# Sorting offset maps to pixels: a transposition with a full permutation table in place of products with a zero-one table

## Chip, cores, metric
One core of one Trainium2 chip runs the whole kernel in one launch. The metric is device time of that core in microseconds, the median of several runs, beside one profiled execution.

## What is computed
The input x is 8 images of 128 channels and 64 by 64 pixels, float32. Layer 0 adds to x a deformable convolution of the group-normalised x; layer 1 adds a spectral convolution. All of the change lies in layer 0:

```python
om = _grouped_conv(x, offset_w, offset_b, DG)          # 54 maps: 36 offsets, 18 masks
off = om[:, :DG * 2 * KK].reshape(B, DG, KK, 2, Ho, Wo)
mask = jax.nn.sigmoid(om[:, DG * 2 * KK:]).reshape(B, DG, KK, Ho, Wo) * 2.0
py = off[:, :, :, 0] + (ky.reshape(KK, 1, 1) * DIL + grid_y[None, :, None])
px = off[:, :, :, 1] + (kx.reshape(KK, 1, 1) * DIL + grid_x[None, None, :])
val = _bilinear_gather(xg, py, px) * mask[:, :, None]
out = jnp.einsum('bgckhw,ogck->bohw', val, w)
```

Layer 1 is rfft2, a product with complex weights for 64 by 32 modes, and irfft2, and it needs the group statistics of layer 0's output over each image.

## The kernel before
Layer 0 takes the images one after another (b), each in 9 steps (t, 0 to 8) of eight rows. The order on every engine is written out by hand, with semaphores between the engines.

In a step TensorE (PE) first samples: `sample` (L650) multiplies patches of x with sampling weights `samp` and writes `v_ps`, four banks of PSUM; ScalarE (ACT, L324) copies the upper half and VectorE (DVE, L485) the lower half to `val`. Group g + 1 of a step may start when group g - 1 has been copied, as two groups of banks alternate. Then PE interleaves two things: `conv` (L711 to L715), nine taps with the convolution's weights into `conv_ps`, for the rows of the step before; and `turn_weights` (L696), which transposes the sampling weights `outer` of the next step, tap by tap, into `turn_ps`, from where ACT (L349) copies them to `samp`. DVE makes `outer` (L503 to L518) from the sorted maps `omt`, and adds the convolution's result to the band of x (L570).

The maps of image b + 1 are made while image b is worked on, in two quarters q. For q = 0 this is in step t = 0 (`first_step`, no `conv` there), for q = 1 in step t = 8 (`last_step`):

- `maps_tap` (L664) computes the offset convolution. Its output, 27 maps of one group and one row block in 32 partitions (5 are padding), lies with the maps on the partitions and the pixels along the row.
- `maps_bias` (ACT, L331) copies it with the bias to `om32[0]` and `om32[1]`, 128 by 512 each.
- `sort_half` (PE, L676) turns it so that the pixels are on the partitions and puts the 54 maps in the order in which the hats need them. For each 128 columns `a` (4 of them) and each m in 0, 1 there is one product: `om32[m]` as the stationary 128 by 128 tile, and `select`, 128 by 108, zeros and ones, as the moving one. Two halves i of four products go to `sort_ps[i]`, which are the banks `v_ps[0][1]` and `v_ps[1][1]` (the trace calls them v_ps).
- `maps_sorted` (ACT) reads them: L342 copies the offsets of one `a`, L343 takes the sigmoid of its masks, to `omt`.

In `first_step` both halves stand together at the end, behind the last two taps of `turn_weights`; the next thing on PE is `sample(b, 1)`, whose group g = 1 writes the banks of `sort_ps` and therefore waits for `maps_sorted` (`s_cp`, `s_sig`). In `last_step` the halves stand between `turn_weights` of taps 3, 4 and 5 and the rest of `conv`.

Images 1 to 7 get their maps in this way, so there are 7 first steps and 7 last steps with sorts. The maps of image 0 are made ahead of everything, both quarters (`maps`, `sort_maps`); that stretch also holds the statistics of image 1, in which GpSimd (POOL) centres the pixels of image 0 (L296, in eight pieces) and only then takes the root for image 1 (L289), which DVE's L463 waits for.

SyncE issues the DMAs of layer 0; seven of them load constants ahead of PE's first instruction, `select` among them. Layer 1 starts when layer 0 is over; it streams its weights `wspec` through `pool` (L1337).

Of the kernel before, what the change touches and what calls it, by code (L numbers as in the profile page):

```python
# [17 lines left out]
OMC = DG * 3 * TAPS  # L18
# [13 lines left out]
OMP = 32  # L32
OMH = OMC // 2
QUARTER = 4
# [5 lines left out]
def offset_channel(n):  # L40

    kind, ky, g, kx = n // 18, n // 6 % 3, n // 3 % 2, n % 3
    k = 3 * ky + kx
    return 2 * NMASK + TAPS * g + k if kind == 2 else 2 * (TAPS * g + k) + kind


def constants_l0():

    hat = np.zeros((128, 2, 3, 4, UNITS, WIN), np.float32)
    e, x = np.arange(128) // W, np.arange(128) % W  # L50
    for ky in range(3):
        for a in range(4):
            hat[:, 0, ky, a] = ((2 * (a + ky) + e) % 4 + 2)[:, None, None] - np.arange(WIN)
    column = 4 * (np.arange(WIN) % 2) + np.arange(WIN) // 2
    for u in range(UNITS):
        hat[:, 1, :, :, u] = ((x + 2 * (u % 3)) % 4 + 2)[:, None, None, None] - column
    same = (np.arange(C)[:, None] // 4 == np.arange(C) // 4)
    return {"c_hat": hat.reshape(128, 144, WIN), "c_select": select_offsets(), "c_group": (same / 4).astype(np.float32), "c_ident": np.eye(128, dtype=np.float32)}


def offset_slot(g, j):

    return j // 2, 2 * (g ^ (j // 2)) + j % 2
# [19 lines left out]

def select_offsets():

    sel = np.zeros((QUARTER, OMP, 2, 2, OMC), np.float32)
    for n in range(OMC):
        g, o = divmod(offset_channel(n), OMH)
        for j in range(QUARTER):
            i, q = offset_slot(g, j)  # L90
            sel[q, o, i, j % 2, n] = 1
    return sel.reshape(128, 2, 2 * OMC)


def build_l0(nc, x, xq, wofp, bofp, wconv, c_hat, c_select, c_group, c_ident, c_fw, c_fh, c_ih, c_iw, tables, xnt, x1, fint, B):

    with ExitStack() as ctx:
        def sb(name, shape, dt=F32):
            return ctx.enter_context(nc.sbuf_tensor(name, shape, dt))
# [11 lines left out]
        val = [sb(f"val{i}", [128, TAPS, 8, PC]) for i in range(2)]  # L111
        patch = [sb(f"patch{i}", [128, NPATCH, C]) for i in range(2)]
        wof, bof, wcv = sb("wof", [128, TAPS, OMP]), sb("bof", [128, 2]), sb("wcv", [128, TAPS, 128])
        select = sb("select", [128, 2, 2 * OMC])
        group, ident = tables["group"], tables["ident"]
        base, near = sb("base", [128, 144, WIN]), [sb(f"near{i}", [128, 144, WIN]) for i in range(3)]
        rowh = [sb(f"rowh{i}", [128, 72, WIN]) for i in range(3)]
# [1 line left out]
        om32 = [sb(f"om32{g}", [128, 512]) for g in range(DG)]  # L119
# [11 lines left out]
        off_ps, sort_ps = [v_ps[g][0] for g in range(DG)], [v_ps[i][1] for i in range(2)]  # L131
# [492 lines left out]
        def _(pe):  # L624
# [44 lines left out]
            def sort_half(n, q, i):  # L669

                if i == 0:
                    pe.wait_ge(s_om, PRIME + 2 * (2 * n + q + 1))
                for a in (2 * i, 2 * i + 1):
                    for m in range(2):
                        at = 216 * (a % 2) + 108 * m
                        ins = pe.matmul(sort_ps[i][:, at:at + 108], om32[m][:, 128 * a:128 * a + 128], select[:, m, :], start=True, stop=True)  # L676
                ins.then_inc(s_ot, 1)

            def maps(n, q):
# [3 lines left out]
            def sort_maps(n, q):  # L683
                for i in range(2):
                    sort_half(n, q, i)
# [64 lines left out]
            def last_step(b, ahead):  # L750

                for k in range(TAPS):
                    if k % 3 == 0:
                        turn_weights(b + 1, 0, k // 3)
                    if k == 0:
                        sampled_copied(b, NCH)
                    maps_tap(b + 1, 1, k)
                    if ahead and k == 5:
                        group_variance(b + 2)
                        spread_mean(b + 2)  # L760
                turn_weights(b + 1, 0, 3)
                conv(b, NCH - 1, 0)
                conv(b, NCH - 1, 1)
                sort_half(b + 1, 1, 0)
                turn_weights(b + 1, 0, 4)
                sort_half(b + 1, 1, 1)
                for k in range(5, TAPS):
                    turn_weights(b + 1, 0, k)
                    conv(b, NCH - 1, k - 3)
                for k in range(6, TAPS):  # L770
                    conv(b, NCH - 1, k)
# [740 lines left out]
def build(nc, B, x, xq, woff, boff, wofp, bofp, wconv, wspec, c_hat, c_select, c_gsel, c_gpos, c_grow, c_group, c_ident,  # L1512
          c_fw, c_fh, c_ih, c_iw, out):
    xnt = nc.dram_tensor("xn_scratch", [SROWS, 4, SBLK, C], F32, kind="Internal").ap()
    x1 = nc.dram_tensor("x1_scratch", [B, C, PIX], F32, kind="Internal").ap()
    with ExitStack() as ctx:
        tables = {n: ctx.enter_context(nc.sbuf_tensor("table_" + n, [128, 128], F32)) for n in ("ident", "group", "fw", "fh", "ih", "iw")}
        with nc.sbuf_tensor("fint", [1, 1], I32) as fint:
            build_l0(nc, x, xq, wofp, bofp, wconv, c_hat, c_select, c_group, c_ident, c_fw, c_fh, c_ih, c_iw, tables, xnt, x1, fint, B)
            build_general(nc, fint, x, woff, boff, wconv, c_gsel, c_gpos, c_grow, c_group, c_ident, x1, B)  # L1520
        build_l1(nc, x1, wspec, tables, out, B)
# [31 lines left out]
```

How the kernel before makes its waits and increments, by code:

```python
        @block.sync  # L183
# [6 lines left out]
            sp.dma_start(xraw[:, PIX // 2:], x[0, :, PIX // 2:]).then_inc(s_x, 16)  # L190
            for dst, src in ((group, c_group), (ident, c_ident), (wof, wofp), (bof, bofp), (select, c_select), (base, c_hat), (wcv, wconv)):
                sp.dma_start(dst[:], src).then_inc(s_const, 16)
            for name, src in (("fw", c_fw), ("fh", c_fh), ("ih", c_ih), ("iw", c_iw)):
                sp.dma_start(tables[name][:], src).then_inc(s_late, 16)
            sp.wait_ge(s_samp0, 1)
            zero = samp[:].rearrange("p g r c -> p (g r c)")
            for r in (0, H + 4):
# [2 lines left out]
            def load_band(b, m, use):  # L200
                i = m % 2
                sp.wait_ge(s_st[i], PRIME + 16 * use)
                sp.dma_start(band[i][:], x[bass.ds(b, 1), :, 512 * m:512 * m + 512].rearrange("a c p -> c (a p)")).then_inc(s_bx[i], 16)
# [1 line left out]
            def store_band(b, m):  # L206
                sp.wait_ge(s_band, PRIME + NCH * b + m + 1)
                sp.dma_start(x1[bass.ds(b, 1), :, 512 * m:512 * m + 512].rearrange("a c p -> c (a p)"), band[m % 2][:]).then_inc(s_st[m % 2], 16)
# [1 line left out]
            def load_patch(b, t):  # L210
                for c in range(max(t - 1, 0), min(t, NCH - 1) + 1):
                    sp.wait_ge(s_xs[c % 4], PRIME + 16 * (2 * b + c // 4 + 1))
                for h in range(2):
                    at = 8 * t if t == TILES - 1 else 8 * t + 4 * h
                    for d in range(2):
```

## Time and profile before

| | us |
|---|---|
| median of 3 runs | 2203.98 (2201.46 to 2207.41) |
| profiled execution, its own time | 2204.2 |
| its span, first to last instruction | 2202.3 |
| PE busy | 1992.4 (90%) |
| PE weight loads (PEld) busy | 1552.7 (71%) |
| DVE busy | 1348.6 (61%) |
| ACT busy | 884.2 (40%) |

The profiled execution lies 0.2 us above the median. Layer 0 takes roughly the first 1,345 us of the span. PE is split in two rows of the profile, matmuls (PE) and weight loads (PEld), which overlap. Ends of matmuls are modelled, so for the cost of one, starts are compared. A float32 product is recorded as two matmuls with a weight load each; a transposition as one.

### The profile page before, as it was taken

The page shows a single profiled execution, that of the slowest core. Times are in us where ns is not written, and L with a number is a line of the kernel's source. Part 1 is how long each engine was busy: PE and PEld are TensorE (multiplying, and loading weights), DVE is VectorE, ACT ScalarE, POOL GpSimd, SP SyncE. Part 2 cuts the span into 40 slices and gives each one's busy share as a digit, 9 for nine tenths or more (in the row PEclk, how much of TensorE's full clock was granted, in tenths as well). Part 3 has the DMA queues.
Part 4 walks back from the last instruction along what each step waited for, and adds up shares of the span by engine and source line. Part 5 has one row for each costly group of instructions (what it writes and reads, how often), then busy time and mean ns, then how long its engine had stood idle before and what let it go on. Part 6 is the DMA issues. An engine that isn't in the chain of part 4 may idle for free. (4 is left out here: it accounts for less than half of the span.)

```text
span 2202.3 us, 63762 instructions
## 1 busy us (share of the span) xinstructions
PE 1992.4 (90%) x28063; PEld 1552.7 (71%) x28063; DVE 1348.6 (61%) x2064; ACT 884.2 (40%) x1685; POOL 133.4 (6%) x99
## 2 busy tenths in 40 slices
PE   6899999999999999999999997978888887888788
PEld 3576776676676776776776776966666666666688
DVE  4887786786776776776776863753433434343334
ACT  3453644544644544544544443612222222222243
POOL 3110000010010000100100000000000000000000
PEclk9899999999999999999999998999999999999999
DMA  6354364354454454354354334559999999999988
GB/s 210 93 166 133 76 170 121 88 173 107 104 157 106 107 154 111 102 159 111 98 135 105 85 88 194 210 220 418 411 417 413 415 416 417 415 414 413 403 332 332
DMA packets 122630, 484.43 MB, mean 220 GB/s; under 512 B 14064, under 2 KB 48112, under 8 KB 73200
## 3 DMA queue, kind: packets, MB, share of 16 engines
q1 hardware_dynamic: 120048, 463.52, 60.9%
q0 software_dynamic: 2304, 16.78, 1.8%
q8 instruction: 226, 3.70, 0.7%
q14 instruction: 52, 0.43, 0.1%
HBM read 429.65 MB, written 50.59 MB: 218 GB/s over the span
## 5 line engine op out<-in xcount | busy, mean ns | idle before, releaser
L349 ACT ACTIVATE samp<-turn_ps 128x512 f32<-128x512 f32 x624 | 347.4, 597 | 261.3 <-PE turn_ps L696 261.3
L518 DVE TENSOR_TENSOR outer<-rowh,near 128x768 f32<-128x768 f32 (+1 forms) x464 | 375.3, 869 | 102.1 <-PE turn_ps L696 102.0
L696 PEld LDWEIGHTS turn_ps<-table_ident,outer 128*128 128x128 f32 x2496 | 285.5, 141 | 149.8 <-issue 95.4
L1337 PE MATMUL l_ps<-pool,xin 128*16 128x128 f32 x8192 | 275.9, 276 | 125.8 <-DMA pool<-wspec 120.6
L696 PE MATMUL turn_ps<-table_ident,outer 128*128 128x128 f32 x2496 | 342.5, 276 | 10.2 <-DVE outer L518 8.3
L324 ACT ACTIVATE val<-v_ps 128x432 f32<-128x432 f32 (+1 forms) x408 | 199.5, 504 | 359.4 <-PE v_ps L650 350.6
L650 PE MATMUL v_ps<-samp,patch 64*64 64x144 f32 (+1 forms) x9248 | 319.0, 280 | 22.1 <-DVE val L485 14.0
L1337 PEld LDWEIGHTS l_ps<-pool,xin 128*16 128x16 f32 x8192 | 204.2, 97 | 179.0 <-DMA pool<-wspec 145.8
L650 PEld LDWEIGHTS v_ps<-samp,patch 64*64 64x64 f32 x9248 | 270.1, 133 | 79.5 <-ACT val L324 46.7
L1249 DVE COPY xin<-l_ps 128x512 f32<-128x512 f32 x128 | 88.5, 691 | 370.4 <-PE l_ps L1337 289.9
L485 DVE COPY val<-v_ps 128x432 f32<-128x432 f32 (+1 forms) x384 | 217.8, 580 | 95.0 <-PE v_ps L650 84.7
L714 PE MATMUL conv_ps<-val,wcs 128*128 128x384 f32 (+1 forms) x768 | 270.4, 433 | 0.0
L711 PE MATMUL conv_ps<-val,wcs 128*128 128x512 f32 x384 | 195.8, 595 | 0.5 <-ACT val L324 0.5
L715 PEld LDWEIGHTS conv_ps<-val,wcs 128*128 128x128 f32 x768 | 145.2, 189 | 62.2
L715 PE MATMUL conv_ps<-val,wcs 128*128 128x128 f32 (+1 forms) x768 | 187.8, 326 | 0.0
L296 POOL TENSOR_TENSOR stage<-xn,mu 128x512 f32<-128x512 f32 x64 | 108.1, 1690 | 870.2 <-DMA xn<-xq 870.1
L1207 ACT ACTIVATE xin<-l_ps 128x256 f32<-128x256 f32 x128 | 49.0, 383 | 268.6 <-PE l_ps L1373 265.2
L664 PE MATMUL v_ps<-xpad,wof 64*32 64x512 f32 x2304 | 137.8, 601 | 1.0 <-ACT xpad L314 1.0
L714 PEld LDWEIGHTS conv_ps<-val,wcs 128*128 128x128 f32 x768 | 125.8, 190 | 7.6 <-issue 0.5
L1216 ACT ACTIVATE slots<-l_ps 128x512 f32<-128x512 f32 x64 | 63.3, 1062 | 148.7 <-PE l_ps L1390 148.7
L570 DVE TENSOR_TENSOR band<-conv_ps,band 128x512 f32<-128x512 f32 x64 | 44.2, 690 | 110.2 <-PE conv_ps L715 109.3
L503 DVE TENSOR_TENSOR near<-omt,base 128x1152 f32<-128x1152 f32 x64 | 86.0, 1343 | 18.2 <-ACT omt L342 18.2
(109 smaller groups left out, 1965.3 us busy)
## 6 DMA issues: line engine op xcount, KB each, us to landing
pool<-wspec SPq DMA_DIRECT2D x256, 1024.0 KB, 8.7
patch<-xn_scratch SPq DMA_DIRECT2D x288, 256.0 KB, 4.6
xn<-xq SPq DMA_DIRECT2D x64, 256.0 KB, 5.5
band<-x SPq DMA_DIRECT2D x64, 256.0 KB, 2.8
xn_scratch<-stage SPq DMA_DIRECT2D x64, 256.0 KB, 5.3
x_scratch<-band SPq DMA_DIRECT2D x64, 256.0 KB, 5.2
xin<-x_scratch SPq DMA_DIRECT2D x15, 1024.0 KB, 7.2
xraw<-x SPq DMA_DIRECT2D x7, 2048.0 KB, 8.6
```

What stands on the lines that cost most here:

```text
L296: pool.tensor_tensor(stage[c % 4][:], xn[c % 2][:].rearrange("p (a c) -> p a c", c=C), mu[:, None, :].to_broadcast([128, 4, C]), ALU.subtr ...
L324: act.activation(val[t % 2][:, k0:, 0:4, 12 * g:12 * g + n], v_ps[0][g % 2][:, 0:432].rearrange("p (k r c) -> p k r c", r=4, c=12)[:, k0:, ...
L349: act.activation(samp[:, :, 4 * k:4 * k + 4, 2 * (k % 3):2 * (k % 3) + W], turn_ps[bank(i, k)][:].rearrange("p (g r c) -> p g r c", g=DG, ...
L485: dve.tensor_copy(val[t % 2][:, :, 4:8, 12 * g:12 * g + n], v_ps[1][g % 2][:, 0:432].rearrange("p (k r c) -> p k r c", r=4, c=12)[:, :, :, ...
L518: return dve.tensor_tensor(dst, rows[:, :, :, None].to_broadcast([128, n, WIN, WIN]), cols[:, :, None, :].to_broadcast([128, n, WIN, WIN]) ...
L650: ins = pe.matmul(out[:, k0 // 12:, x0:x1, 4 * slot:4 * slot + 4], patch[t % 2][64 * h:64 * h + 64, j, CG * d:CG * (d + 1)], src[:, k0 // ...
L664: ins = pe.matmul(off_ps[i][OMP * slot:OMP * (slot + 1), :], wof[CG * g:CG * (g + 1), k, :], xpad[CG * g:CG * (g + 1), at:at + 8, dx:dx + ...
L696: ins = pe.transpose(turn_ps[bank(i, k)][:, 256 * g + 128 * j:256 * g + 128 * j + 128], src, ident[:])
L711: ins = pe.matmul(out, wcs[:, k, :], val[i][:, k, :, cols], start=(k == 0), stop=False)
L714: pe.matmul(out[:, 0:8 - n, :], wcs[:, k, :], val[i][:, k, n:8, cols], start=False, stop=False)
L715: ins = pe.matmul(out[:, 8 - n:8, :], wcs[:, k, :], val[1 - i][:, k, 0:n, cols], start=False, stop=(k == 8))
L1337: ins = pe.matmul(m_ps[n % 2][32 * j:32 * j + 2 * B, q * C:(q + 1) * C], xs[n % 2][:, k, (1 - r) * B:(3 - r) * B], wt[:, k % (NB // 2), r, :],
```

## The change
`select` grows from 108 to 128 columns for each m: the 20 rows of it that belong to padding maps get a one each in the 20 new columns, so that each of the two 128 by 128 tables is a full permutation. `sort_half` then calls the transposition in place of the product, with `om32` as the data and the permutation where the identity usually stands. The columns 108 to 127 of each result (padding) land in PSUM where the next result, which starts 108 columns on, overwrites them; those of the last one are not read. Nothing is moved: waits, signals, order and what reads the result stay.

```diff
 def select_offsets():
-    sel = np.zeros((QUARTER, OMP, 2, 2, OMC), np.float32)
+    sel = np.zeros((128, 2, 128), np.float32)
     for n in range(OMC):
         g, o = divmod(offset_channel(n), OMH)
         for j in range(QUARTER):
             i, q = offset_slot(g, j)
-            sel[q, o, i, j % 2, n] = 1
-    return sel.reshape(128, 2, 2 * OMC)
+            sel[OMP * q + o, i, OMC * (j % 2) + n] = 1
+    rest = [OMP * q + o for q in range(QUARTER) for o in range(OMH, OMP)]
+    for i in range(2):
+        sel[rest, i, np.arange(2 * OMC, 128)] = 1
+    return sel
...
-        select = sb("select", [128, 2, 2 * OMC])
+        select = sb("select", [128, 2, 128])
...
                         at = 216 * (a % 2) + 108 * m
-                        ins = pe.matmul(sort_ps[i][:, at:at + 108], om32[m][:, 128 * a:128 * a + 128], select[:, m, :], start=True, stop=True)
+                        ins = pe.transpose(sort_ps[i][:, at:at + 128], om32[m][:, 128 * a:128 * a + 128], select[:, m, :])
```

## Rows read from the trace of the kernel before

**Rows 1.** Busy time by stretch (us; records; granted clock, DMA share, GB/s).

```profile
100.00:1200.00 1100.00, 1081.45 (x13722) 791.19 (x13721) 822.65 (x1143) 538.70 (x1063) 96.89 (x60) 1.00 0.46 124
```

**Rows 2.** Waits of PE, longest in total first: us in total, times, longest.

```profile
PE l_ps L1337 <- DMA pool<-wspec: 120.6, 129, 2.7
...
PE v_ps L650 <- DVE val L485: 14.0, 56, 2.4
...
PE v_ps L676 <- ACT om L331: 5.7, 9, 1.4
```

**Rows 3.** The line of the sort: ns min/median/max, first and last start.

```profile
L676 PE MATMUL v_ps<-select,om x256: 253/275/360, 34.5 to 1194.0; 128*128 128x108 f32 x128
```

**Rows 4.** Timeline of the first last step: start us, us, instruction.

```profile
219.91 1.03 PE L676 MATMUL v_ps<-select,om 128*128 128x108 f32 x8
...
220.78 0.60 PE L696 MATMUL turn_ps<-table_ident,outer 128*128 128x128 f32 x4
221.04 0.30 ACT L342 ACTIVATE omt<-v_ps 128x144 f32<-128x144 f32 x1 [1.43 <-PE v_ps L676]
...
221.22 1.04 PE L676 MATMUL v_ps<-select,om 128*128 128x108 f32 x8
...
221.62 0.63 ACT L349 ACTIVATE samp<-turn_ps 128x512 f32<-128x512 f32 x1
...
222.09 0.60 PE L696 MATMUL turn_ps<-table_ident,outer 128*128 128x128 f32 x4
...
222.53 1.02 PE L711 MATMUL conv_ps<-val,wcs 128*128 128x512 f32 x2
...
223.39 0.60 PE L696 MATMUL turn_ps<-table_ident,outer 128*128 128x128 f32 x4
```

**Rows 5.** Timeline of ACT in the second first step.

```profile
248.26 1.08 ACT L349 ACTIVATE samp<-turn_ps 128x512 f32<-128x512 f32 x2
249.66 0.29 ACT L342 ACTIVATE omt<-v_ps 128x144 f32<-128x144 f32 x1 [0.32 <-PE v_ps L676]
249.84 0.23 ACT L343 ACTIVATE omt<-v_ps 128x72 f32<-128x72 f32 x1
249.96 0.30 ACT L342 ACTIVATE omt<-v_ps 128x144 f32<-128x144 f32 x1
250.12 0.25 ACT L343 ACTIVATE omt<-v_ps 128x72 f32<-128x72 f32 x1
250.49 0.30 ACT L342 ACTIVATE omt<-v_ps 128x144 f32<-128x144 f32 x1
...
250.96 0.26 ACT L343 ACTIVATE omt<-v_ps 128x72 f32<-128x72 f32 x1
```

**Rows 6.** The same stretch, PE.

```profile
248.42 2.04 PE L676 MATMUL v_ps<-select,om 128*128 128x108 f32 x16 [0.40 <-ACT om L331]
```

**Rows 7.** The same stretch, weight loads.

```profile
250.38 0.62 PEld L650 LDWEIGHTS v_ps<-samp,patch 64*64 64x64 f32 x24
251.28 1.58 PEld L650 LDWEIGHTS v_ps<-samp,patch 64*64 64x64 f32 x48 [0.28 <-ACT omt L342]
```

**Rows 8.** Timeline of the start, where image 1's statistics are made.

```profile
61.35 1.26 POOL L296 TENSOR_TENSOR stage<-xn,mu 128x512 f32<-128x512 f32 x1 [0.49 <-DMA xn<-xq]
...
62.78 0.29 DVE L458 COPY mu<-x_ps 128x128 f32<-128x128 f32 x1 [0.29 <-POOL stage L296]
...
63.16 0.16 DVE L463 TENSOR_TENSOR gs<-gs 128x1 f32<-128x1 f32 x1
...
70.50 1.57 PEld L696 LDWEIGHTS turn_ps<-table_ident,outer 128*128 128x128 f32 x8 [8.53 <-DVE outer L518]
```

**Rows 9.** Busy time by stretch, around the fall of the clock.

```profile
62.60:70.40 7.80, 0.00 (x0) 0.00 (x0) 7.33 (x9) 3.64 (x5) 2.21 (x3) 0.50 0.85 212
70.40:76.20 5.80, 5.70 (x48) 2.68 (x56) 5.80 (x8) 2.34 (x3) 1.40 (x1) 0.50 0.30 89
```

**Rows 10.** Timeline: one of the longest waits of PE for DVE.

```profile
968.85 3.15 PE L650 MATMUL v_ps<-samp,patch 64*64 64x144 f32 x88 [2.35 <-DVE val L485]
```

## The prediction
> **What bounds the kernel.** I first read busy time by stretch, to see who works all the time where the change lies. From 100 to 1200 us PE is busy for 1081.45 of 1100 us at a granted clock of 1.00, DVE for 822.65, ACT for 538.70, and the DMA engines for 46% [rows 1]. So between those times PE's instruction stream sets the pace. Next I read PE's list of waits, to see whether that busy time hides dependence on another engine [rows 2]. The largest entry, 120.6 us, belongs to layer 1, which starts after layer 0 has ended, so what layer 0 saves reaches the end whole. In layer 0, PE waits for DVE's copies 14.0 us in 56 times, and for ACT's biased maps ahead of the sort 5.7 us in 9 times. No wait for a patch's DMA is in the list. Last I read the sort's own line [rows 3] and then the timeline around it, once in a last step [rows 4] and once in a first step [rows 5 to 7], because whether PE time comes off the end depends on what is queued behind it.
>
> **What one sort costs PE.** The change's 128 calls (8 images, 2 quarters, 8 products) show as 256 matmuls [rows 3], each with its weight load: two pairs a product. A half sort is 8 pairs. In the last step the first half starts at 219.91 and the transpositions behind it at 220.78, that is 0.87 us for 8, or 0.109 us a pair; the second takes from 221.22 to 222.09, 0.87 again [rows 4]. Between them stands the nearest thing to what replaces them: 4 transpositions of float32, 128 by 128, from 220.78 to 221.22 and from 222.09 to 222.53, 0.44 us each time, 0.11 us a call [rows 4]. The new half sort is 4 such calls with the same tile as the stationary operand and a 128-column table as the moving one. The pair costs the same although its moving operand has 108 columns in one case and 128 in the other, so I take 0.44 us for the new half. Saved: 0.43 us a half, 0.87 us a quarter. Could the permutation cost more than the identity? No row shows a transposition with a permutation. The bounds are 0.44 us (as the identity) and 0.87 us (nothing gained); I take the first, as it differs from the identity only in where the ones stand. The 20 columns by which a result overlaps the next are written in order by the same engine; I price that at nothing, with the same upper bound.
>
> **Last steps, seven of them.** Behind the sort on PE stand the transpositions of taps 5 to 8 and the rest of the convolution. PE shows no wait at any of these starts in [rows 4]. Would ACT now hold them up? PE waits there for ACT's copy of the tap two before. ACT's first read of the sort starts in this trace at 221.04, just behind the first half, and will follow that half 0.43 us earlier; its reads of the second half come behind that half and move too. The tap 4 copy starts at 221.62 behind the first reads and ends at 222.25; it moves to 221.82. The tap 6 transposition that needs it starts at 223.39 and moves to 222.52 [rows 4], which leaves 0.7 us of margin. So the full 0.87 us comes off: 7 x 0.87 = 6.1 us.
>
> **First steps, seven of them.** Here both halves stand together and the next group but one on PE waits for ACT. PE sorts from 248.42 and begins to sample at 250.38; group 1 starts at 251.28 after a wait for ACT's read of the sort [rows 6, 7], which ends at 250.96 + 0.26 = 251.22 [rows 5]. PE would begin to sample at 250.38 - 0.87 = 249.51, but group 1 is released by ACT. ACT's tap copies end at 248.26 + 1.08 = 249.34, and it then idles 0.32 us for the first half, to 249.66. With a half in 0.44 us that wait goes: the start moves by 0.30 us, to about 249.36. A second gap lies between the halves: within the first one the four starts are 249.66, 249.84, 249.96, 250.12, so by the same spacing (0.12 after a sigmoid) the next would be 250.24, and it is 250.49; the second half of the sort was late. That is 0.25 us more. ACT's end moves by 0.55 us, to 250.67, and group 1 to about 250.73. The other 0.32 us of the 0.87 turn into idle time of PE between group 0 and group 1. Behind that everything hangs on PE again, as group 2 needs the copies of group 0, which start when PE is through with it and ACT is free, both earlier. So 7 x 0.55 = 3.9 us. The bounds are 0.30 (the second gap isn't closed) and 0.87 (ACT isn't the limit), 2.1 and 6.1 us.
>
> **The start: nothing.** The two sorts for image 0 also lose 0.87 us each, and ACT's reads after them end earlier, so sampling of step 0 would start up to 1.5 us sooner. But DVE's L458 already waits 0.29 us for POOL's last centred piece, at 62.78; that piece, at 61.35, had waited for its own DMA, POOL's root for image 1 stands behind it, and DVE's L463 at 63.16 waits for that [rows 8]. None of these hang on PE. DVE then makes the sampling weights, and PE, after 8.53 us without a weight load, starts at 70.50 as before [rows 8]. The cover is gone only if POOL's pieces come earlier too, and then it is worth up to 1.5 us. The larger table is 20,480 bytes more on the seven constant loads ahead of PE's first instruction; at the 212 GB/s that the DMAs moved in a busy stretch nearby [rows 9] this is 0.1 us, which I leave out.
>
> **Sum.** 6.1 + 3.9 = 10.0 us off the profiled execution's own 2204.2 us, which is 0.2 us above the median of the runs: 2194.2 us.
>
> **A rule on the clock.** The trace shows the granted clock at 0.50, the lower level of 1.2 GHz, from 62.6 to 76.2 us, after PE had stopped, and the weight loads of 8 transpositions take 1.57 us there [rows 8, 9], against 0.88 us from start to start at 2.4 GHz, twice the 0.44 of [rows 4]. From 100 to 1200 us, with some 36 transpositions in each of its steps, it is 1.00 [rows 1]. The Trainium skill, page "TensorE: Matmul & The Clock Gate", section "Part 4: PE-mode transpose", says that the fast clock does not engage for transposes because they do not count as busy in the same way. By that rule the sort would end as in rival (e). The trace does not agree, as its transpositions run at 0.11 us a call within a stretch of full clock.
>
> **Rivals.**
> (a) Only the last steps gain. If ACT's reads in the first steps don't move, for example because the copies of taps 7 and 8 end later than I think, 6.1 us come off: 2198.1. Against it: ACT's 0.32 us of idleness there names PE [rows 5].
> (b) Everything gains, the first steps 0.87 and the start 1.5: 7 x 1.74 + 1.5 = 13.7, so 2190.5. Against it: group 1 stands right behind ACT's last read in all seven first steps, and POOL holds the start.
> (c) The change doesn't do what it says: the transposition with a full table is as dear as the product (two passes): 0 saved, 2204. The row against it is the 0.44 us for four [rows 4].
> (d) Slower: the clock falls behind the sorts, because PE now idles some 0.3 us more ahead of group 1 and does fewer products. In the stretch that did fall, PE got half the clock for 13.6 us [rows 9], so one fall costs up to 6.8 us of PE's work; two falls eat the 10.0 us, three make the kernel slower by over 0.3%, one for each first step gives 2194.2 + 47.6 = 2242. Against it: PE idled 2.35 us in one place [rows 10], inside the stretch with the clock at 1.00 [rows 1].
> (e) The sort's transpositions alone run at the lower clock: at 1.57 / 8 = 0.196 us a call [rows 8, 9] a half takes 0.79 us in place of 0.87 and a quarter saves 0.17, 14 of them 2.3, so 2201.9. Against it: [rows 4], as in (c).
>
> **How the numbers follow.** My forecast has 0.68, (a) 0.12, (b) 0.13, (c) 0.04, (d) 0.02, (e) 0.01. The range runs from (b), 2190, to (a) with one more DVE stall like that of [rows 10], 2198.1 + 2.4 = 2200.5. Within 0.3% (6.6 us, about what a measurement can tell here) means above 2197.4. The forecast lies 3.2 us below that; the runs of before scatter by some 3 us around their median, so a part of the forecast's weight and most of (a), (c) and (e) fall within. Faster 0.81, same 0.16, slower 0.03.
>
> **What would show it.** L676 should have 128 records in place of 256, at 0.11 us from start to start. In a last step, from the first sort to the next convolution record (219.91 to 222.53, 2.62 us [rows 4]), 1.75 us should be left. In a first step, ACT's first read of the sort should carry no wait and its eight reads run without a gap; group 1's weight loads should show more idle time than 0.28 us [rows 7], about 0.6. PE's first L696 of step 0 should start at 70.5 still. The time from one image's last step to the next one's should shrink by 1.42 us. I am wrong if a half sort takes more than 0.5 us, if the clock is below 1.00 in the stretch from 100 to 1200, or if PE's waits for DVE and ACT grow by more than 3 us.

## The result and the profile after

The changed kernel takes 2193.81 us (median of 6 runs, 2191.79 to 2195.75) against 2204.26 us for the kernel before (6 runs, 2201.46 to 2207.41). The ratio is 0.9954 with a 95% interval of 0.9942 to 0.9965: 10.1 us less, between 7.7 and 12.8. The profiled execution took 2194.13 us with a span of 2192.2. The forecast was 2194.2. Lines of the changed kernel lie 3 higher than before: L676 is L679, L696 is L699, L342 is L345, L650 is L653.

First the sort's own line in the changed kernel (ns min/median/max, first and last start), which answers to [rows 3]:

```profile
L679 PEld LDWEIGHTS v_ps<-select,om x128: 137/140/143, 34.8 to 1180.2; 128*128 128x128 f32 x128
L679 PE MATMUL v_ps<-select,om x128: 270/273/329, 34.8 to 1180.3; 128*128 128x128 f32 x128
```

The records have halved, 256 to 128. A single matmul lasts as long as before (273 against 275 ns), so the mean duration hides the gain; only the number, and the starts, show it. Next the timeline of the first last step, which answers to [rows 4]:

```profile
219.01 0.60 PE L679 MATMUL v_ps<-select,om 128*128 128x128 f32 x4
...
219.45 0.60 PE L699 MATMUL turn_ps<-table_ident,outer 128*128 128x128 f32 x4
219.71 0.30 ACT L345 ACTIVATE omt<-v_ps 128x144 f32<-128x144 f32 x1 [0.99 <-PE v_ps L679]
...
219.89 0.60 PE L679 MATMUL v_ps<-select,om 128*128 128x128 f32 x4
...
220.32 0.60 PE L699 MATMUL turn_ps<-table_ident,outer 128*128 128x128 f32 x4
...
220.76 1.02 PE L714 MATMUL conv_ps<-val,wcs 128*128 128x512 f32 x2
...
221.62 0.60 PE L699 MATMUL turn_ps<-table_ident,outer 128*128 128x128 f32 x4
```

A half lasts 0.44 us (219.01 to 219.45, 219.89 to 220.32), where it was 0.87. From the first sort to the convolution it is 1.75 us, where it was 2.62. The transposition of tap 6 (221.62) follows with no wait: nothing took the place of what went. Now the second first step, all engines, which answers to [rows 5 to 7]:

```profile
246.49 1.08 ACT L352 ACTIVATE samp<-turn_ps 128x512 f32<-128x512 f32 x2
...
246.65 1.09 PE L679 MATMUL v_ps<-select,om 128*128 128x128 f32 x8 [0.40 <-ACT om L334]
247.44 0.31 ACT L345 ACTIVATE omt<-v_ps 128x144 f32<-128x144 f32 x1
...
247.67 0.62 PEld L653 LDWEIGHTS v_ps<-samp,patch 64*64 64x64 f32 x24 [0.17 <-ACT samp L352]
...
247.89 0.28 ACT L346 ACTIVATE omt<-v_ps 128x72 f32<-128x72 f32 x1
248.00 0.36 ACT L345 ACTIVATE omt<-v_ps 128x144 f32<-128x144 f32 x1
...
248.45 0.34 ACT L346 ACTIVATE omt<-v_ps 128x72 f32<-128x72 f32 x1
...
248.86 1.22 PEld L653 LDWEIGHTS v_ps<-samp,patch 64*64 64x64 f32 x40 [0.57 <-ACT omt L345]
248.89 1.33 PE L653 MATMUL v_ps<-samp,patch 64*64 64x144 f32 x36 [0.33 <-ACT omt L345]
```

ACT no longer waits ahead of its first read, and the gap between its two halves is closed (0.11 from the sigmoid at 247.89 to the next read). PE is through with the sort and begins to sample 247.67 - 246.65 = 1.02 us after the sort's start, where it was 250.38 - 248.42 = 1.96, so here PE saves 0.94 us. Group 1's weight loads start 2.21 us after the sort's start, where it was 251.28 - 248.42 = 2.86 [rows 6, 7], and stand behind an idle time of 0.57 us in place of 0.28: the rest of what PE saved waits for ACT. The list of waits of PE has that as a new entry, the last of these three; the other two were there in [rows 2]:

```profile
PE v_ps L653 <- DVE val L488: 12.1, 57, 2.4
...
PE v_ps L679 <- ACT om L334: 5.7, 9, 1.4
...
PE v_ps L653 <- ACT omt L345: 2.3, 7, 0.3
```

### The profile page after: what moved, and what is told of

Its sections match the earlier page's. It is cut to its first block and busy times, and to the rows that moved or that the text cites. A ratio compares the mean times of both kernels' runs of the same rounds, so it can differ in the third digit from the quotient of the medians.

```text
span 2192.2 us, 63506 instructions
## 1 busy us (share of the span) xinstructions
PE 1981.7 (90%) x27935; PEld 1541.4 (70%) x27935; DVE 1345.5 (61%) x2064; ACT 880.8 (40%) x1685; POOL 134.1 (6%) x99
## 5 line engine op out<-in xcount | busy, mean ns | idle before, releaser
L699 PEld LDWEIGHTS turn_ps<-table_ident,outer 128*128 128x128 f32 x2496 | 285.5, 141 | 149.9 <-issue 95.3
L699 PE MATMUL turn_ps<-table_ident,outer 128*128 128x128 f32 x2496 | 342.5, 276 | 10.3 <-DVE outer L521 8.3
L653 PE MATMUL v_ps<-samp,patch 64*64 64x144 f32 (+1 forms) x9248 | 319.2, 281 | 23.2 <-DVE val L488 12.1
L653 PEld LDWEIGHTS v_ps<-samp,patch 64*64 64x64 f32 x9248 | 271.7, 133 | 79.7 <-ACT val L327 48.6
```

The source lines that it names most:

```text
L653: ins = pe.matmul(out[:, k0 // 12:, x0:x1, 4 * slot:4 * slot + 4], patch[t % 2][64 * h:64 * h + 64, j, CG * d:CG * (d + 1)], src[:, k0 // ...
L699: ins = pe.transpose(turn_ps[bank(i, k)][:, 256 * g + 128 * j:256 * g + 128 * j + 128], src, ident[:])
```

## The experiments

All kernels were timed against the kernel before on the same chip. Two intervals in the traces serve as rulers, from the start of one sort to the start of the next. The first runs from the first last step's sort to the first-step sort behind it and holds one last step's two halves. The second runs from the first-step sort of image 7's maps to their last-step sort and holds one first step's sort and what ACT then does to PE. It repeats to 0.02 us between profiles of equal code, as none of the longer waits of PE for DVE, called DVE stalls below, fell in it.

| kernel | ratio to before, 95% | last step to first step, us | first step to last step, us |
|---|---|---|---|
| before | | 28.51 | 132.37 |
| changed | 0.9954 (0.9942 to 0.9965) | 27.64 | 131.73 |
| last_only | 0.9979 (0.9970 to 0.9987) | 27.63 | 132.38 |
| first_only | 0.9986 (0.9977 to 0.9995) | 28.51 | 131.73 |
| start_only | 0.9997 (0.9988 to 1.0006) | 28.51 | 132.38 |
| wide_product | 1.0003 (0.9993 to 1.0014) | 28.54 | 132.40 |
| identity | 0.9957 (0.9944 to 0.9971) | 27.63 | 131.72 |
| twice | 0.9997 (0.9987 to 1.0007) | 28.51 | 132.30 |
| banks_turned | 0.9941 (0.9927 to 0.9954) | 27.64 | 131.24 |
| banks_product | 1.0000 (0.9991 to 1.0009) | 28.51 | 132.18 |
| after_again | 0.9955 (0.9942 to 0.9968) | 27.64 | 131.72 |
| banks_turned_2 | 0.9937 (0.9925 to 0.9948) | 27.64 | 131.25 |

**One part alone: last_only, first_only, start_only.** The transposition is used under one condition each, and the product stays elsewhere.

```diff
-                        ins = pe.transpose(sort_ps[i][:, at:at + 128], om32[m][:, 128 * a:128 * a + 128], select[:, m, :])
+                        if n > 0 and q == 1:        # first_only: n > 0 and q == 0; start_only: n == 0
+                            ins = pe.transpose(sort_ps[i][:, at:at + 128], om32[m][:, 128 * a:128 * a + 128], select[:, m, :])
+                        else:
+                            ins = pe.matmul(sort_ps[i][:, at:at + 108], om32[m][:, 128 * a:128 * a + 128], select[:, m, 0:108], start=True, stop=True)
```

> The transposition only in the seven last steps; the seven first steps and image 0 keep the product. My theory: a last step saves its full 0.87 us of PE time, 6.1 us together, so about 2198 against 2204.3; in the trace a last step's two halves last 0.44 us each and the first steps still show ACT waiting 0.32 us ahead of its first read. Rival (ACT's reads also hold the last steps, or the gain comes from elsewhere): below 3 us.

> The transposition only in the seven first steps. My theory: 0.65 us each, as ACT's eight reads set when group 1 may start, 4.6 us together, about 2199.7. Rival 1: PE's time counts in full, 0.87 us each, 6.1 us, 2198.2. Rival 2: ACT hides all of it, 2204.

> The transposition only for the two sorts of image 0. My theory: sampling of step 0 begins about 1.5 us sooner, but the first transposition of step 1's weights stays at 70 to 70.5 us, since it hangs on POOL's pieces; time within 0.5 us of 2204.3. Rival: it moves by 1.5 us and the time is 2202.8.

Measured: 0.9979 is 4.6 us less (2.9 to 6.6), 0.9986 is 3.1 us less (1.1 to 5.1), 0.9997 is no difference that can be measured. The times alone decide little: the expected 6.1 us lies near the upper edge of last_only's interval and its rival, below 3 us, just reaches the lower edge; first_only's interval holds the expected 4.6 and leaves out both of its rivals (6.1 and 0); start_only's (0.9988 to 1.0006) holds both 0 and the rival's 1.5 us. The rulers separate the parts: last_only shortens the first by 0.88 us and leaves the second, first_only leaves the first and shortens the second by 0.64. The first-step row of last_only still shows ACT's wait:

```profile
249.08 0.29 ACT L345 ACTIVATE omt<-v_ps 128x144 f32<-128x144 f32 x1 [0.32 <-PE v_ps L682]
```

The start is best seen in start_only, whose timeline of DVE and POOL answers to [rows 8]:

```profile
57.97 0.38 PE L727 MATMUL x_ps<-mv,table_group 128*128 128x1 f32 x2
...
61.29 1.26 POOL L299 TENSOR_TENSOR stage<-xn,mu 128x512 f32<-128x512 f32 x1 [0.66 <-DMA xn<-xq]
62.51 0.55 POOL L292 TENSOR_TENSOR gs<-gs,power 128x1 f32<-128x1 f32 x1
62.59 0.29 DVE L461 COPY mu<-x_ps 128x128 f32<-128x128 f32 x1 [1.99 <-POOL stage L299]
...
63.10 0.16 DVE L466 TENSOR_TENSOR gs<-gs 128x1 f32<-128x1 f32 x1 [0.22 <-POOL gs L292]
...
70.44 0.90 PE L702 MATMUL turn_ps<-table_ident,outer 128*128 128x128 f32 x3 [10.18 <-DVE outer L521]
```

DVE is ready 1.9 us sooner and waits 1.99 us for POOL in place of 0.29. Its L466, the former L463, then waits for POOL's root and starts at 63.10, where it was 63.16. PE's matmuls wait 10.18 us in place of 8.34 and start at 70.44, as at 70.50 before. The whole saving at the start turned into waits.

**What a product costs: wide_product.** The product is kept, with the 128-column table.

```diff
-                        ins = pe.transpose(sort_ps[i][:, at:at + 128], om32[m][:, 128 * a:128 * a + 128], select[:, m, :])
+                        ins = pe.matmul(sort_ps[i][:, at:at + 128], om32[m][:, 128 * a:128 * a + 128], select[:, m, :], start=True, stop=True)
```

> The product is kept, with the table of 128 columns in place of 108. My theory: a pair is paced by its weight load of 128 columns, 0.109 us, so a half stays at 0.87 us and the time at 2204.3. Rival (the moving columns set the pace): 128 for 108 makes it 0.13 us a pair, 14 quarters of 16 pairs add some 4.5 us, 2208.8, and part of the change's gain would be told wrongly.

Measured: 1.0003, and the rulers grow by 0.03 us only. In its timeline a half lasts 0.89 us:

```profile
219.92 1.05 PE L679 MATMUL v_ps<-select,om 128*128 128x128 f32 x8
220.81 0.60 PE L699 MATMUL turn_ps<-table_ident,outer 128*128 128x128 f32 x4
```

So 20 more columns cost 0.02 us in 8 pairs, and the rival, which wanted 0.16, falls. A pair with 108 or 128 moving columns has nearly the same pace. That it is the weight load which sets it was my reading of it; these runs leave the load at 128 columns throughout and don't test that half.

**The table: identity.** The transposition takes the plain identity, so the maps aren't put in order.

```diff
-                        ins = pe.transpose(sort_ps[i][:, at:at + 128], om32[m][:, 128 * a:128 * a + 128], select[:, m, :])
+                        ins = pe.transpose(sort_ps[i][:, at:at + 128], om32[m][:, 128 * a:128 * a + 128], ident[:])
```

> The transposition takes the plain identity as its table, so the maps are turned but not put in order, and what layer 0 computes from them differs. My theory: the table's content costs nothing, 0.11 us a call, 2193.8 as the changed kernel. Rival (the permutation costs something): faster than the changed kernel, its calls shorter than 0.11 us from start to start.

Measured: 0.9957, and both rulers as in the changed kernel to 0.01 us. Where the ones stand costs nothing.

**The number of pairs: twice.** Each transposition is issued two times to the same place.

```diff
-                        ins = pe.transpose(sort_ps[i][:, at:at + 128], om32[m][:, 128 * a:128 * a + 128], select[:, m, :])
+                        for _ in range(2):
+                            ins = pe.transpose(sort_ps[i][:, at:at + 128], om32[m][:, 128 * a:128 * a + 128], select[:, m, :])
```

> Every transposition of the sort is issued twice to the same place. My theory: what counts is the number of weight loads and matmuls, 16 in a quarter as in the product, so a half lasts 0.87 to 0.88 us again, and the time is that of the kernel before, 2204.3 within 1 us. Rival (a transposition differs from a product in more than its number, or the gain had another source): the time stays near 2193.8 or goes well past 2206.

Measured: 0.9997, with the first ruler back at 28.51 and the second at 132.30. The timeline of its first last step:

```profile
222.26 1.03 PE L680 MATMUL v_ps<-select,om 128*128 128x128 f32 x8
...
223.13 0.60 PE L700 MATMUL turn_ps<-table_ident,outer 128*128 128x128 f32 x4
```

Eight transpositions last 0.87 us, as four products did. In a first step a little is left over:

```profile
250.77 1.97 PE L680 MATMUL v_ps<-select,om 128*128 128x128 f32 x16 [0.40 <-ACT om L334]
252.67 0.89 PE L653 MATMUL v_ps<-samp,patch 64*64 64x96 f32 x24
```

Sixteen transpositions take 1.90 us there up to the first sampling, where eight products took 1.96 [rows 6, 7]; the second ruler lacks the same 0.07 us. With the pairs put back, the gain is gone but for that: it was their number. The 0.07 us fit the spacing of the starts inside the sort: 0.112 us from one pair of a product to the next and 0.109 between transpositions, with 0.20 against 0.17 behind the very first. Why these differ is not shown.

**What holds the first steps: banks_turned, banks_product.** In the seven first steps the sorted maps go to `conv_ps` and `x_ps`, which nobody uses then. Group 1 of the next sampling no longer waits for ACT's reads of the sort; the convolution behind it takes over that wait. The lines are those of banks_turned; ACT reads from `sort_bank` in the same way, and banks_product makes the same edit to the kernel before.

```diff
+        free_ps = [conv_ps, x_ps]
+
+        def sort_bank(n, q, i):
+            return free_ps[i] if n > 0 and q == 0 else sort_ps[i]
...
                 if i == 0:
                     pe.wait_ge(s_om, PRIME + 2 * (2 * n + q + 1))
+                    if n > 0 and q == 0:
+                        pe.wait_ge(s_band, PRIME + NCH * (n - 1))
+                        pe.wait_ge(s_mu, n + 1)
...
-                        if g == 1 and mapped:
+                        if g == 1 and t == 0:
...
-                        ins = pe.transpose(sort_ps[i][:, at:at + 128], om32[m][:, 128 * a:128 * a + 128], select[:, m, :])
+                        ins = pe.transpose(sort_bank(n, q, i)[:, at:at + 128], om32[m][:, 128 * a:128 * a + 128], select[:, m, :])
...
                     if m == 0:
                         pe.wait_ge(s_ws, PRIME + b + 1)
+                        if b < B - 1:
+                            pe.wait_ge(s_cp, PRIME + 4 * (2 * b + 3))
+                            pe.wait_ge(s_sig, PRIME + 4 * (2 * b + 3))
```

> The changed kernel, and in the seven first steps the sorted maps go to the two banks conv_ps and x_ps, which are free then, so that group 1 of the sampling needs no wait for ACT's reads. My theory: PE's idle time ahead of group 1 (0.33 us, with 0.57 us between weight loads) goes, 0.3 to 0.4 us a first step, 2 to 3 us together, 2191.3. Rival: ACT's copy of group 0, which stands behind its reads, becomes the limit for group 2 and nothing is gained, 2193.8.

> The kernel before with the same change of banks. My theory: PE's idle time ahead of group 1 was 0.28 us between weight loads there, so about 0.2 us a first step, 1.5 us together, 2202.8; the difference to banks_turned is then the full 0.87 us of all 14 quarters, 12.2 us. Rival: no gain, 2204.3.

> The changed kernel again, on the chip of the next kernel. My theory: 10.2 to 10.6 us under the kernel before. Between the sorts of a first step and the next last step 132.5 us, between a last step and the next first step 27.64.

> The changed kernel with the sorted maps of the first steps in the two free banks, again, beside the changed kernel on one chip. My theory: 7 times 0.46 us, 3.2 us under the changed kernel, and 132.06 us from a first step's sort to the next last step's. Rival: the two can't be told apart, within 1 us.

Measured: the second ruler falls by 0.49 us (131.73 to 131.24) with transpositions and by 0.19 us (132.37 to 132.18) with products. The timeline of banks_turned shows sampling run through group 1 while ACT still reads:

```profile
248.45 1.35 PEld L657 LDWEIGHTS v_ps<-samp,patch 64*64 64x64 f32 x48 [0.17 <-ACT samp L356]
...
249.23 0.34 ACT L350 ACTIVATE omt<-x_ps 128x72 f32<-128x72 f32 x1
249.46 1.21 ACT L331 ACTIVATE val<-v_ps 128x432 f32<-128x432 f32 x2
...
250.19 1.46 PEld L657 LDWEIGHTS v_ps<-samp,patch 64*64 64x64 f32 x48 [0.40 <-ACT val L331]
```

All 48 loads of groups 0 and 1 stand in one piece, which confirms that ACT's read of the sort was the limit. The rival's limit is there as well: 0.40 us ahead of group 2, for ACT's copies. With these banks the change is worth 132.18 - 131.24 = 0.94 us a first step, just what PE saves there.

In time, banks_turned took 2189.95 us where 2191.3 was expected, and banks_product's 1.0000 (0.9991 to 1.0009) can't show its 7 x 0.19 = 1.3 us. In the last two runs, side by side on one chip, the changed kernel took 9.9 us less than the kernel before by its ratio, just under the 10.2 to 10.6 expected, and banks_turned_2 was at 2188.32 us against 2193.60: 5.3 us apart, where 3.2 was expected and the ruler gives 7 x 0.47 = 3.3. Their intervals against the kernel before (0.9942 to 0.9968 and 0.9925 to 0.9948) still overlap, so the further gain rests on the rulers. banks_turned is the fastest kernel of the study.

## Why the prediction was right

**PE sets the pace of layer 0.** Shown for the last steps, where the work taken off PE came off the interval in full, and twice put it back. In the first steps ACT held back 0.30 of PE's 0.94 us, and banks_turned freed that.

**A half in 0.44 us in place of 0.87.** Shown in the seven last steps. In all seven first steps both halves together went from 1.96 to 1.02 us, so the saving of a quarter is 0.94 us there and not the 0.87 of the forecast, which had carried it over from the last step. The identity's transposition was the right row to price a permutation by, and identity closes what was open there. The overlap of 20 columns shows no cost: the four transpositions of a half, which overlap, take the same 0.44 us as those of `turn_weights`, which don't.

**Last steps, 7 x 0.87.** The ruler gives 0.87. 6.1 us.

**First steps, 7 x 0.55.** The mechanism was as forecast, the size a little small: 0.64 by the second ruler, 2.86 - 2.21 = 0.65 in the timeline, 4.5 us in place of 3.9. From one last step to the next that makes 1.51 us in place of 1.42. The term that was off is the start of ACT's first read. I let it begin where the tap copies end; it began at 247.44 while they ended at 247.57, so that one activation's record overlaps the end of the one before by 0.13 us.

**The start: nothing.** Shown by the waits of start_only; its time could not tell 1.5 us. PE's first transposition of step 1 began at 70.11 in the changed kernel. Over the twelve profiles it began between 69.6 and 70.9 in the six that sort image 0 with single transpositions, and between 70.2 and 72.9 in the other six. The two ranges overlap; a gain of a few tenths is not excluded.

**The sum.** By these terms it is 6.1 + 4.5 = 10.6 us, against 10.0 forecast and 10.1 (7.7 to 12.8) measured. In the two profiled executions the difference of the marks is less smooth than the sum suggests. At the last sort of all it is 1191.91 - 1179.11 = 12.8 us: 6 x 0.87 and 7 x 0.65 make 9.8, up to the first sort there is a difference of 1.05, and the rest is mostly DVE stalls (0.75 and 2.35 us before, 0.80 after). Layer 0 ends 12.3 us sooner (its last transposition starts at 1343.46 and at 1331.17), as the last sort gave 0.87 more and a fall of the clock took 1.4. Layer 1 then took 858.8 us before and 861.0 after, which gives the 10.1. In the eight kernels from last_only to banks_product, with the same layer 1, it took 855.8 to 861.2 us. So that the forecast met the median to 0.4 us is partly luck; the terms are what the runs confirm.

**The rivals.** (a) and (c) fall by first_only and the sort's own line. (b) was half right in that the first steps gave a bit more than forecast, and wrong on the start. (e), and with it the rule of the Trainium skill (page "TensorE: Matmul & The Clock Gate", section "Part 4: PE-mode transpose") that transposes don't engage the fast clock, doesn't fit this case: in the 28 half sorts of images 1 to 7 the transpositions start 0.11 us apart (0.16 behind the first of a first step), and from 100 to 1200 us the granted clock of the changed kernel was 1.00. They stand between products, though; what the clock does under transpositions alone no run here shows. (d) asked for falls of the clock behind the sorts, and none came there. Its mechanism showed itself in another place, below, at a price of 1.2 to 1.4 us a fall and not the 6.8 of the rival.

## What to carry to other kernels

Price an operation of TensorE by the starts of its records and by their number, not by the mean duration: here a float32 product and a float32 transposition last the same 0.27 us each record, but the product has two. Where data is only put in order, a transposition with a permutation as its table does the sorting for the price of the turning. Here the table was made full with the padding; a table with empty rows was not tried. And ask for each place separately what stands behind the shortened work: the halved sort was worth 0.87 us in one place, 0.64 in another and nothing in a third, and in the second place other banks for its result gave back the other 0.30. Last, measure the saving in each place too: the same sort gave PE 0.87 us in one and 0.94 in the other.

## What was not expected of the hardware

**The same idle time lets the clock fall in some executions and not in others.** In step 1 of the last image PE waits 2.41 us for DVE in every one of the 12 profiles. In 7 of them the 88 matmuls behind it take 3.15 us, as in the kernel before at 1217.74; in 5 they take 4.38 to 4.54, in the changed kernel, last_only, first_only, wide_product and banks_product, with transpositions and with products alike. In the changed kernel:

```profile
1204.07 4.52 PE L653 MATMUL v_ps<-samp,patch 64*64 64x144 f32 x88 [2.42 <-DVE val L488]
```

Busy time by stretch there (us, then PE, PEld, DVE, ACT, POOL, granted clock, DMA share, GB/s):

```profile
1204.10:1207.50 3.40, 3.40 (x64) 3.40 (x68) 1.43 (x3) 1.01 (x2) 0.00 (x0) 0.54 0.02 5
```

For 3.4 us the granted clock was about half, the 1.2 GHz level, which cost 1.37 us. after_again has a further fall, behind a DVE stall of 2.10 us:

```profile
959.35 4.43 PE L653 MATMUL v_ps<-samp,patch 64*64 64x144 f32 x88 [2.10 <-DVE val L488]
```

Behind stalls of 2.13 us in last_only (at 803.16), 2.35 in the kernel before [rows 10] and 3.12 in banks_turned (at 959.36) the clock held. My argument against rival (d), that PE had idled 2.35 us once with the clock at 1.00, was therefore too strong: one such row shows that it can hold, not that it does. Nor does a granted clock of 1.00 over a long stretch exclude a fall. In after_again the stretch from 100 to 1200 us also reads 1.00, since 3.4 us at half clock are 0.15% of it.

**Where the DVE stalls come from.** Beside the wait in step 1 of the last image, PE's waits for DVE's copies of 0.5 to 3.1 us come in other places in eleven of the twelve profiles, also in kernels whose work there is identical. Two things on DVE's side stand ahead of the longer ones. The kernel before, ahead of the wait of [rows 10]:

```profile
955.71 1.29 DVE L432 BATCH_NORM_STATS2 stats<-xraw 128x6 f32<-128x512 f32 x2 [2.02 <-DMA xraw<-x]
...
961.16 6.43 DVE L518 TENSOR_TENSOR outer<-rowh,near 128x768 f32<-128x768 f32 x7
962.87 1.70 POOL L296 TENSOR_TENSOR stage<-xn,mu 128x512 f32<-128x512 f32 x1 [15.27 <-DMA xn<-xq]
```

The seven products of L518 took 6.43 us where 5.36 is usual, and DVE had waited 2.02 us for a DMA of x before them. The changed kernel has the same 6.43 us in that step, at 949.87, but no wait for the DMA, and PE waits only 0.23 us. Over the profiles, a stall between 100 and 1200 us that follows such a wait for the DMA is longer than it by 0.32 to 0.34 us, from 0.68 after 0.36 to 3.12 after 2.79. So its length follows the landing of that DMA.

The longer products go with POOL. In the changed kernel an operation on one column took 1.22 us, and 0.14 in the kernel before:

```profile
58.98 1.30 POOL L299 TENSOR_TENSOR stage<-xn,mu 128x512 f32<-128x512 f32 x1 [2.15 <-DMA xn<-xq]
59.08 1.22 DVE L449 TENSOR_TENSOR gs<-mv,gs 128x1 f32<-128x1 f32 x1
```

It ends as POOL's piece does. In the twelve profiles every DVE instruction of layer 0 that took over 0.3 us more than the median of its line and shape, 218 in all, overlaps one of POOL's pieces. Many other DVE instructions overlap one and are not longer, and no run moves POOL's work, so that POOL holds them up is the reading that fits and is not tested.
